# Two attention stages: output products in groups of four key tiles, three banks for the maxima, and the row of maxima through DRAM

### What is the reference?

```python
def attention_0(q, k, v):                     # per head: q, k, v are 1024 x 32
    attn = einsum('qd,kd->qk', q * scale, k)
    attn = attn + rel_h[:, :, None] + rel_w[:, None, :]
    return einsum('qk,kd->qd', softmax(attn, axis=-1), v)

def attention_1(q, k, v):
    scores = einsum('qd,kd->qk', q, k) / 384 ** 0.5
    return einsum('qk,kd->qd', softmax(scores, axis=-1), v)

x = x + attention_0(groupnorm(x)) @ proj0.T
t = t + attention_1(layernorm(t)) @ proj1.T + b_proj
t = t + moe(layernorm(t))                     # top 2 of 8 experts, 384 -> 1536 -> 384
```

### What was edited?

Each head is now two blocks of four steps: scores and maxima of four key tiles, then the output products of the four tiles before them (in the first block those of the head before, and its sums). There are eight buffers of probabilities instead of five. The maxima go round three banks instead of two, and take query tiles of every eighth query; in attention 1 their operand has 96 rows, of which 64 on the query side are zero. VectorE writes the maxima of a head, a DMA stores them to DRAM and another loads them as one row of the query operand (97 rows instead of 104); the transpose and ScalarE's placing are gone. The multiply by the reciprocals, and the addition of the projection's bias to the stream, move from VectorE to GpSimd. The last head has two additions on GpSimd, and more products with ones on TensorE. The loads and stores on the SP queue are put in another order.

```diff
-NP = 5
+NP = 8
-TURN = (7, 5)
-PLACED = (0, 2, 4, 6, 8)
-BEHIND = 2
+ADDS_LAST = 2
+MAX_BANK = (0, 1, 2, 0, 1, 2, 0, 1, 2, 0, 1, 2, 0, 1, 2, 1)
+MAX_BACK = (4, 2, 4, 3, 3, 3, 3, 3, 3, 3, 3, 3, 3, 3, 3, 2)
+OUT_BANK = 7
...
+                def load_row(h, b):
+                    sp.wait_ge(mc_ok[L], h + 1)
+                    sp.sem_inc(m_free, 1)
+                    sp.dma_start(row_dram[b].rearrange("(p t) -> p t", t=TT), f(mcol[:, b, :])).then_inc(st_row, 16)
+                    wait(sp, st_ok[L], TT * (h - 1))
+                    sp.sem_inc(m_free, 1)
+                    sp.wait_ge(st_row, 16 * (L * NH + 1) + 16 * h)
+                    sp.sem_inc(m_free, 1)
+                    sp.dma_start(f(qa[b][96:97, :]), row_dram[b].unsqueeze(0)).then_inc(ld_row[b], 16)
...
                 sp.wait_ge(st_q[L][1], 16 * 16)
+                load_row(0, 0)
                 load_m(2, 0)
-                load_a(2, 0)
+                load_row(1, 1)
                 load_m(3, 1)
-                store(0, 0, 0)
                 with sp.Fori(0, (NH - 4) // 4) as q:
                     for n in range(4):
-                        h = q * 4 + n + 3
-                        load_m(h + 1, n % 2)
-                        load_a(h, 1 - n % 2)
+                        h = q * 4 + n + 1
+                        load_a(h + 1, n % 2)
+                        load_row(h + 1, n % 2)
+                        load_m(h + 3, n % 2)
...
+                def multiply(h, b):
+                    wait(pool, st_o[L][b], 32 * (h - b))
+                    pool.wait_ge(o_rc[L], 4 * (h + 1))
+                    pool.sem_inc(pool_in, 1)
+                    pool.tensor_tensor(osb[b][:], vsb[:, 0, :], rec[:], ALU.mult).then_inc(o_ok[L], 1)
...
+                        for g in (1, 2):
+                            pool.memset(f(qm[i][g * HD:(g + 1) * HD, :]), 0.0).then_inc(qm_zero, 1)
...
+                pool.tensor_tensor(t[:], t[:], bproj[:, L:L + 1, :].broadcast_to([P, TT, C]), ALU.add).then_inc(biased, 1)
...
-                kr = 96 if L == 0 else 32
+                kr = 96
                 def max_scores(h, b, qt):
...
                     for half in range(2):
-                        wait(pe, mx_ok[L], 2 * (TT * h + qt) + half - 1)
-                        mm(ps[:, half, :], qm[b][0:kr, qt * P:(qt + 1) * P],
+                        i = 2 * qt + half
+                        wait(pe, mx_ok[L], 2 * TT * h + i - MAX_BACK[i] + 1)
+                        mm(ps[:, MAX_BANK[i], :], qm[b][0:kr, qt:N:TT],
                            km[b][0:kr, half * HALF:(half + 1) * HALF], start=True, stop=True).then_inc(sm_ok[L], 1)
-
-                def turn_max(h, b):
...
                 def head(h, b, first=False, left=2):
-                    for s in range(TT):
-                        scores(h, b, s)
-                        for later, qt in (MAXIMA_FIRST if first else MAXIMA)[s]:
-                            if left >= later:
-                                max_scores(h + later, b if later == 2 else 1 - b, qt)
-                        if s >= BEHIND:
-                            out_product(h, b, s - BEHIND)
+                    adds = ADDS[L] if left else ADDS_LAST
+                    for four in range(TT // 4):
+                        for s in range(4 * four, 4 * four + 4):
+                            scores(h, b, s)
+                            for later, qt in (MAXIMA_FIRST if first else MAXIMA)[s]:
+                                if left >= later:
+                                    max_scores(h + later, b if later == 2 else 1 - b, qt)
+                        if four > 0:
+                            for s in range(4):
+                                out_product(h, b, s, adds)
                         elif not first:
-                            out_product(h - 1, 1 - b, TT + s - BEHIND)
-                        if s == BEHIND - 1 and not first:
-                            sums(h - 1, 1 - b)
-                        if s == TT - AHEAD and left >= 1:
-                            turn_max(h + 1, 1 - b)
+                            for s in range(4, TT):
+                                out_product(h - 1, 1 - b, s, ADDS[L])
+                            sums(h - 1, 1 - b, ADDS[L])
...
-                        if 3 <= s < 7 and not first:
-                            invert_sums(h - 1, s - 3)
-                        if s == 6 and not first:
-                            output(h - 1, 1 - b)
+                        if s >= 4 and not first:
+                            invert_sums(h - 1, s - 4)
```

More of the change, by code:

```diff
@@ L78, in build_program @@
         ys_dram = nc.dram_tensor("ys", [FILLED * P, C], F32).ap()
+        row_dram = [nc.dram_tensor(f"row{b}", [N], F32).ap() for b in range(2)]
         t = sb("t", [P, TT, C])
@@ L137, in build_program @@
         rec = put("rec", [P, QUARTER])
-        bd = put("bd", [P, 2, REL, 4])
+        bd = vsb[:].rearrange("p a b -> p (a b)")[:, 0:2 * REL * 4].rearrange("p (w i g) -> p w i g", w=2, g=4)
         tab = put("tab", [P, 2, REL])
         mhalf = put("mhalf", [P, 2, TT, 2])
-        mcol = put("mcol", [P, 2, TT])
-        negd = put("negd", [TT, TT])
+        mcol = put("mcol", [P, 2, TT], F32R)
         kf = prob[:, 0:2, :]
@@ L231, in build_program @@
         mc_ok = [sem(f"mc_ok{L}") for L in L2]
-        mT_ok = [sem(f"mT_ok{L}") for L in L2]
-        r_ok = [sem(f"r_ok{L}") for L in L2]
+        st_row = sem("st_row")
+        ld_row = [sem(f"ld_row{i}") for i in L2]
+        qm_zero = sem("qm_zero")
         st_ok = [sem(f"st_ok{L}") for L in L2]
@@ L336, in _ @@
             sp.dma_start(bqk[:], a["bqk"]).then_inc(ld_bq, 16)
-            for dst, name in ((ebf, "eb"), (ident[:], "ident"), (negd[:], "negd"), (before[:], "before")):
+            for dst, name in ((ebf, "eb"), (ident[:], "ident"), (before[:], "before")):
                 sp.dma_start(dst, a[name]).then_inc(ld_c, 16)
@@ L442, in _ @@
                                              zero[:].unsqueeze(1).broadcast_to([P, size, C])).then_inc(zero_st, 16)
-                        store(h - 2, 1 - n % 2, n + 1, q)
+                        store(h - 1, n % 2, n, q)
+                load_a(NH - 2, 0)
+                load_row(NH - 2, 0)
+                store(NH - 4, 0, NH - 4)
                 load_a(NH - 1, 1)
+                load_row(NH - 1, 1)
                 if L == 1:
@@ L486, in _, with add_tiles @@
             for L in L2:
-                def add_tiles(h, b, last=False):
-                    for n in range(1, ADDS[L] + 1):
+                def add_tiles(h, b, first=False, last=False):
+                    adds = ADDS_LAST if last else ADDS[L]
+                    for n in range(1, adds + 1):
                         if n == 2 and not last:
@@ L501, in add_tiles @@
                             pool.tensor_tensor(acc[b], acc[b], prob[:, n % NP, :], ALU.add).then_inc(a_ok[L], 1)
+                    if not first:
+                        multiply(h - 1, 1 - b)
+                def multiply(h, b):
[3 more added lines that the diff above has]
+                    pool.tensor_tensor(osb[b][:], vsb[:, 0, :], rec[:], ALU.mult).then_inc(o_ok[L], 1)
                 def take_v(h, b):
@@ L511, in take_v @@
                     pool.tensor_copy(va[b][:], vf[:, :, cols]).then_inc(va_ok[L], 1)
+                if L == 0:
+                    pool.wait_ge(ld_c, 16 * 16)
+                    pool.wait_ge(ld_t, 16)
+                else:
+                    pool.wait_ge(sm_ok[0], 2 * TT * NH)
+                    pool.wait_ge(o_ok[0], NH)
+                    pool.sem_inc(pool_in, 1)
+                    for i in L2:
+                        for g in (1, 2):
+                            pool.memset(f(qm[i][g * HD:(g + 1) * HD, :]), 0.0).then_inc(qm_zero, 1)
+                    pool.wait_ge(tn_ok[0], TT)
+                    pool.wait_ge(qm_zero, 4)
+                    pool.sem_inc(pool_in, 1)
+                pool.tensor_tensor(t[:], t[:], bproj[:, L:L + 1, :].broadcast_to([P, TT, C]), ALU.add).then_inc(biased, 1)
                 take_v(0, 0)
-                add_tiles(0, 0)
+                add_tiles(0, 0, first=True)
                 add_tiles(1, 1)
@@ L585, in scores @@
                         pe.wait_ge(ld_a[L][b], (h - b) * 8 * n_a + 16 * n_a)
-                        pe.wait_ge(r_ok[L], h + 1)
+                        pe.wait_ge(ld_row[b], 8 * (h - b) + 8 * L * NH + 16)
                     wait(pe, p_ok[L], TT * h + s - 1)
                     for half in range(2):
-                        out = ps[:, 2 + 2 * (s % 2) + half, :]
+                        out = ps[:, 3 + 2 * (s % 2) + half, :]
                         cols = slice(half * HALF, (half + 1) * HALF)
-                        last = mm(out, ka[b][:, s * P:(s + 1) * P], qa[b][:, cols], start=True, stop=(L == 1))
+                        last = mm(out, ka[b][0:97, s * P:(s + 1) * P], qa[b][0:97, cols], start=True, stop=(L == 1))
                         if L == 0:
```

(20 more changed lines are left out.)

29 lines of the change are left out of this document (10 added, 19 removed).

### Where does the old version spend its time?

The page is one execution under the profiler, slowest core; times in us unless marked ns, Lnnn a source line. Parts: engine busy times, 40 slices in busy tenths (PEclk is TensorE's granted clock), DMA queues, the critical chain, the costliest instruction groups (busy, mean ns, idle before and its releaser), DMA issues.

```text
span 1051.4 us, 17622 instructions
## 1 busy us (share of the span) xinstructions
PE 943.1 (90%) x6029; PEld 625.0 (59%) x6030; DVE 539.0 (51%) x903; ACT 421.2 (40%) x774; POOL 307.3 (29%) x168
## 2 busy tenths in 40 slices
PE   4968899999999899999999999814999999999992
PEld 3456455555554444433444444514999999999992
DVE  4324667676774535534777775560244334433424
ACT  0211265665656222434666766221334323422420
POOL 0000175765758100333565647032000000000203
PEclk9989699999999999756999999856999999999997
DMA  8556523424334039113364556062256246345214
GB/s 280 113 127 175 226 71 98 129 78 120 103 84 147 5 68 233 30 41 106 116 202 127 187 150 207 27 229 79 74 189 232 94 164 229 130 165 192 75 52 135
DMA packets 73951, 139.03 MB, mean 132 GB/s; under 512 B 10800, under 2 KB 48688, under 8 KB 73904
## 3 DMA queue, kind: packets, MB, share of 16 engines
q1 hardware_dynamic: 62736, 120.42, 37.6%
q10 hardware_dynamic: 9120, 11.74, 3.4%
q0 software_dynamic: 2048, 6.29, 1.9%
HBM read 91.29 MB, written 43.45 MB: 128 GB/s over the span
## 4 chain that ended last, share of the span: by engine, by line
PE 72%; DVE 8%; issue 7%; POOL 7%; DMA 3%; ACT 2%; ACTq 1%; SPq 1%; DVEq 0%; POOLq 0%
PE ps L601 13%; PE ps L575 11%; PE ps L591 11%; PE ps L776 10%; PE ps L765 9%; PE ps L562 6%; PE ps L593 4%; POOL qf L501 3%; PE ps L696 2%; PE ps L650 2%; PE ps L672 2%; POOL xs L526 2%; POOL gy L533 2%; DVE w_lo L980 1%; DVE mhalf L860 1%
## 5 line engine op out<-in xcount | busy, mean ns | idle before, releaser
L860 DVE TENSOR_REDUCE mhalf<-ps 128x1 f32<-128x512 f32 x384 | 248.1, 686 | 142.9 <-PE ps L575 138.9
L1043 ACT ACTIVATE prob<-ps 128x1024 f32<-128x1024 f32 x192 | 196.5, 1024 | 146.0 <-PE ps L593 75.3
L501 POOL TENSOR_TENSOR qf<-qf,prob 128x1024 f32<-128x1024 f32 x84 | 205.5, 2447 | 22.3 <-POOL qf L501 9.6
L591 PE MATMUL ps<-qa,ka 104*128 104x512 f32 x384 | 164.4, 470 | 3.6 <-ACT qa L1056 2.9
L765 PE MATMUL ps<-xT,w 128*128 128x128 f32 x1440 | 165.6, 277 | 1.4 <-ACT xT L1114 1.4
L765 PEld LDWEIGHTS ps<-xT,w 128*128 128x128 f32 x1440 | 165.0, 193 | 1.8 <-issue 1.8
L575 PE MATMUL ps<-km,qm 96*128 96x512 f32 (+1 forms) x384 | 150.3, 466 | 4.8 <-DVE mhalf L860 2.8
L601 PE MATMUL ps<-prob,va 128*32 128x256 f32 x1536 | 129.5, 411 | 0.3 <-issue 0.2
L1136 ACT ACTIVATE h_f<-ps,b1c 128x128 f32<-128x128 f32 x240 | 66.9, 378 | 148.8 <-PE ps L765 148.8
L591 PEld LDWEIGHTS ps<-qa,ka 104*128 104x128 f32 x384 | 68.6, 200 | 83.0 <-issue 59.5
L575 PEld LDWEIGHTS ps<-km,qm 96*128 96x128 f32 (+1 forms) x384 | 70.1, 201 | 69.6 <-DVE mhalf L860 42.0
(11 more groups left out here) (129 smaller groups left out, 914.6 us busy)
## 6 DMA issues: line engine op xcount, KB each, us to landing
w<-in_w SPq DMA_DIRECT2D x24, 768.0 KB, 7.4
w_raw<-in_w SPq DMA_DIRECT2D x24, 768.0 KB, 11.9
heads<-parts SPq DMA_DIRECT2D x56, 256.0 KB, 4.6
qa<-heads SPq DMA_DIRECT2D x24, 256.0 KB, 3.8
ka<-heads SPq DMA_DIRECT2D x24, 256.0 KB, 4.3
qb<-heads SPq DMA_DIRECT2D x12, 512.0 KB, 5.3
xs<-zero SPq DMA_DIRECT2D x8, 768.0 KB, 4.9
qm<-heads SPq DMA_DIRECT2D x12, 384.0 KB, 3.7
```

Source lines behind the costliest of these rows:

```text
L501: pool.tensor_tensor(acc[b], acc[b], prob[:, n % NP, :], ALU.add).then_inc(a_ok[L], 1)
L591: last = mm(out, ka[b][:, s * P:(s + 1) * P], qa[b][:, cols], start=True, stop=(L == 1))
L860: v.tensor_reduce(mhalf[:, b, qt, half:half + 1], ps[:, half, :], AX.X, ALU.max).then_inc(mx_ok[L], 1)
L1043: act.activation(prob[:, s % NP, :], ps[:, 2 + 2 * (s % 2):4 + 2 * (s % 2), :].rearrange("p a b -> p (a b)"), ACT.Exp).then_inc(p_ok[L], 1)
```

### How fast was the old version?

| what | value |
|---|---|
| time, median of three runs (lowest to highest) | 1052.12 us (1039.26 to 1052.98) |
| span of the profiled execution; its runs' median | 1051.4 us; 1052.12 us |
| busy over the span: PE, DVE, ACT, POOL | 943.1 (90%), 539.0 (51%), 421.2 (40%), 307.3 (29%) us |
| attention 0, heads 0 to 11, in the timeline | about 122 to 347 us |
| attention 1, heads 0 to 11, in the timeline | about 431 to 652 us |
| PE busy in the windows from 164 to 311 us and from 535 to 625 us | 99% and more |
| one head of attention 1 at full clock (545.73 to 560.69 us) | 14.96 us |
| ACT, exponential of one key tile (128x1024) | 1024 ns, x192 |
| DVE, two maxima back to back, in the timeline | 1.29 us |
| DVE, reciprocal of a quarter of the sums (128x64) | median 542 ns, x96 |
| ACT, placing the row of maxima (8x128) | 349 ns, x192 |
| granted PE clock, 425-445, 445-462, 462-480, 480-500 us | 0.75, 0.50, 0.50, 0.67 |
| granted PE clock, windows from 500 to 652 us | 1.00 |

### What happened to the run time?

Run time went down by 4.8%.

The changed kernel takes 1000.23 us, the median of four runs (997.24 to 1001.6), against 1052.4 us (1039.26 to 1052.98). The ratio is 0.9515, with a 95% interval from 0.9459 to 0.957: faster by about 5%.

What follows compares the result with a forecast made beforehand. TensorE, busy without a break in both attention stages, was taken to set the time by its order of work. The terms summed as 1052 - 24 + 6 - 20 + 4 = 1018 us, range 990 to 1043.

Steps and rivals of the forecast that it cites:

- the price of going between 128-column and 32-column tiles: In attention 0, changing tile shape there and back twice a head, not eight times, saves 2.0 us a head, 24 us.
- Clock: Early in attention 1, 96-row maxima more likely than not remove or shorten the half-clock stretch: 20 us won.
- Attention 1 at full clock: Attention 1's head goes from 15.0 to 15.5 us as VectorE starves behind three banks: 6 us lost in all.
- the head "of 15.0 us": Length the prediction took for one head of attention 1 at full clock in the kernel before.
- The row of maxima through DRAM: The row's two DMAs show their latency only at head 0 of each stage: 4 us lost in all.
- Off the path: Exp, its eight buffers, ScalarE freed of placing the row, and GpSimd's multiply were given no term in the sum.
- The way to the other side: Strided maxima weights add 0.1 us to each of 384, VectorE waits prolong half clock: about 1075 us; slower 0.12.

### Why was the prediction right in its direction and range, and wrong in two terms?

The prediction was 1018 us, in a range from 990 to 1043, with faster as the likeliest case; 1000.2 us was measured. The 18 us between them lie in attention 1: 30.5 us were won there, where the clock and the head together had been put at 14; the errors of the other two terms nearly cancel. The main cause of the gain is neither the grouping nor the buffers. It is that the maxima of attention 1 read 96 operand rows, 64 of them zero on one side, instead of 32. With that alone the kernel before went from 1052.1 to 1012.7 us, and with that alone taken back the new kernel went from 1000.2 to 1079.0 us.

- **Attention 0: the price of going between 128-column and 32-column tiles, 24 us.** The mechanism held, the size was a little high: 20.7 us. The head went from 18.8 to 17.3 us, 1.5 us instead of 2.0, and with one output product at a time again it was back at 18.8. Groups of two gave 17.8. Six round trips fewer at 0.33 us is 2.0 us; of that I estimate 0.3 us to be lost to the maxima's weights, whose load at a stride of eight elements takes 319 ns instead of about 200, since heads with contiguous weights that did not wait for their row took 16.9 us.
- **Clock: 20 us for the half-clock stretch early in attention 1.** The step held and was low. With the rows alone added to the kernel before, the stretch from the first scores of attention 1 to the second head's eviction fell from 62.5 to 34.1 us, of which about 2 us are the two shorter heads. That the rows do it was only thought likelier than not, so that the term was there at all was in part luck; it was then shown both ways, by adding them and by taking them back. In the new kernel the granted clock in the middle of the stage was 0.64 to 0.68 with 32 rows, 0.77 to 0.83 with 64 and 1.00 with 96, at 1079.0, 1057.3 and 1000.2 us, and in the first two TensorE was never idle there. The kernel with 64 rows ran on another chip, where the kernel before was 20 us faster, so their order is not shown; but on that chip another kernel with 96 rows kept 1.00, so 64 are too few. Nor is it shown whether the clock follows the rows filled or the change of tile shape that 32 and 64 rows bring with them. How much the rows give depends on the run: the kernel before took medians from 1032.3 to 1052.4 us on the chips used.
- **Attention 1 at full clock: 6 us lost.** This step failed, in two places, and came out with the wrong sign. First, the head "of 15.0 us" was misread: the stretch taken from the timeline (545.73 to 560.69 us) holds seven steps, not eight. A head took 16.9 us. Second, it left out that 32-row maxima make TensorE change its tile shape once more in each step, which 96 rows save: at full clock a step of the kernel before went from 1.89 to 1.71 us, and its head from 16.9 to 15.8 us. That VectorE then starves behind three banks was right and even undersized. The grouping costs attention 1 1.0 us a head (15.5 us ungrouped, 16.5 grouped); with VectorE's reciprocals left out the head was 15.7 us, and with two banks 17.3 us. Together with the smaller parts of the change the head goes from 16.9 to 16.5 us: about 0.4 us a head won, where 0.5 us a head lost were predicted.
- **The row of maxima through DRAM: 4 us at the two first heads.** The first scores of attention 0 came 0.8 us later than before, though TensorE stood 6.32 us for the row there (before, 2.29 us for ScalarE), and those of attention 1 no later, with a wait of 0.90 us. From head 1 on the row is in time, but not with "most of a head" to spare: in one head of attention 0 its load was issued at 256.09 us for scores at 259.48, and with 1.6 us of latency the reserve was about 1.8 us. When the row was loaded element by element, 5.6 us slower, that used it up, and the kernel took 1056.6 us.
- **Off the path: exp, the eight buffers, placing the row, the multiply on GpSimd.** That agrees with what the new kernel shows with one output product at a time: it differs from the kernel before with 96 rows by all of these, the third bank, the strided weights and the row through DRAM, and took 1009.4 against 1012.7 us. They were not undone one by one, so a gain and a loss among them could cancel.
- **The way to the other side, 1075 us.** Strided weights do load slower, by 0.12 us, but little of it shows: with one output product at a time the head of attention 0 took 18.8 us with strided weights, as before with contiguous ones. And the waits for VectorE did not lower the clock, which was 1.00 with TensorE busy 94% of the time.

In sum, 52 us are about 39 for the rows, 9 for the grouping (19 won in attention 0, much of it given back in attention 1 and around it) and 3 for the rest. The grouping was right for one stage and wrong for the other: four in attention 0 and two in attention 1 took 986.7 us, with heads of 17.3 and 15.6 us.

### What carries over to other kernels?

Before TensorE's order of work is tuned, look at the granted clock of each stretch: an engine that is busy all the time can still run at half speed, and filling the operand's rows, even with zeros, cost nothing in matmul time here and brought four times what the grouping did (39 and 9 us). Group matmuls of one tile shape, but only as long as the engine that is fed between the groups has buffers for the gap: four together paid where a head had six wide matmuls a step, and cost 1.0 us a head where it had four. Count the steps in a stretch before calling it a head; a marker that comes once a head, such as an eviction, is safer.

### What did the runs show of the hardware?

- The granted clock was at half, 1.2 GHz, with TensorE busy in 18.00 of 18.00 us, when a part of the matmuls used 32 rows (0.50 in the kernel before; 0.64 in the mean over windows of the grouped one, all of them busy), and went down in the mean to 0.77 to 0.83 with 64 rows. With 96 rows it was 1.00, 2.4 GHz, in the same part of the stage, with TensorE busy 94% of the time in the new kernel and 17.89 of 18.00 us in the kernel before. The rows added held zeros on the query side, so it is not the products' values that kept it up. The same 32-row matmuls also ran at 1.00, from 500 to 652 us in the kernel before, so they allow the fall and do not force it. The Trainium skill, "TensorE: Matmul & The Clock Gate", Part 1, says that the clock follows how busy the engine has recently been; by that rule, if busy is read as the profile shows it, neither slow kernel should have fallen, and here the measurement decides.
- With 96 rows the clock fell too where TensorE had just stood still: after a wait of 4.30 us for a late row it was 0.50, and after waits of 1.52 and 1.68 us at the start of attention 1 it was down for about 7 us. After waits of 0.84 to 1.20 us at that place, in five other kernels, it stayed at 1.00.
- A change between 97 rows and 64 or 32 rows costs 0.19 us, one between 97 and 96 nothing. A round trip from 128-column to 32-column tiles costs about 0.33 us in the trace of before, and 1.55 us for six of them in the head, with the slower weight loads in it.
- A weight load of 96x128 with elements 32 bytes apart takes 319 ns in the mean, a contiguous one 203 ns. The Trainium skill, "SBUF — State Buffer", section "Door 1: The DMA port swizzle", says that each access that crosses to a new line of 16 bytes pays a penalty, and that float32 can be strided by up to four elements for free; the direction agrees (the stride here is eight).
- A load of 1024 floats into one partition took 1.6 us from its issue to the first matmul that used them when the source was contiguous, and 7.2 us element by element (one load each).
